# Reordering the instruction streams of VectorE, TensorE and ScalarE in the routing stage of an attention and mixture-of-experts kernel

## What was changed

The three streams of `tail` are put in another order. TensorE transposes lot 0 first, and gates, transpositions and projections alternate more finely; VectorE chooses and settles round 0 before it takes up lot 5, and takes up each later lot's sums only after the one before has been inverted; ScalarE does root and normalisation of lots 5 and 6 ahead of the copies of lot 4 and of the conversion of the first expert weights. A counter of lots moves from `invert` to `gather`, which the new order needs; it adds no instruction. No instruction is added or taken away.

```diff
@@ class Statistics
         nc.vector.tensor_scalar_add(g.sd[:, 1, lot], g.mv[:, lot, 1], EPS).then_inc(self.squared, 1)
+        self.lots += 1
 
     def invert(self, i, lot):
-        self.lots += 1
@@ scalar
             copy_lot(0)
+            copy_lot(1)
             root(4)
-            copy_lot(1)
+            normalise(4)
+            copy_lot(2)
             root(5)
-            normalise(4)
+            copy_lot(3)
+            normalise(5)
+            root(6)
+            normalise(6)
             act.wait_ge(g.in_w1, 16)
             for c in range(PIECES):
                 nc.scalar.copy(piece(g.w1_part[0], c), piece(g.w1_first, c)).then_inc(g.w1_hi, 1)
-            copy_lot(2)
-            copy_lot(3)
-            normalise(5)
-            root(6)
             copy_lot(4)
-            normalise(6)
             copy_lot(5)
+            root(7)
             act.wait_ge(g.in_w2, 16)
             for c in range(PIECES):
                 nc.scalar.copy(piece(g.w2_part[0], c), piece(g.w2_first, c)).then_inc(g.w2_hi, 1)
             copy_lot(6)
-            root(7)
             copy_lot(7)
@@ vector
+            def first_part(i):
+                part.add(i, products, taken)
+                part.gather(i, lot(i))
+
             part.add(4, products, taken)
             part.gather(4, lot(4))
-            invert(4)
-            part.add(5, products, taken)
             dve.wait_ge(s_par, 64)
             then(nc.vector.tensor_add(bias[:, 2, :], bias[:, 0, :], bias[:, 1, :]))
-            part.gather(5, lot(5))
+            invert_last(nc, dve, g, CHUNKS - 1)
+            choose(0)
+            invert(4)
             scale_second_heads(nc, dve, g, 2)
-            invert_last(nc, dve, g, CHUNKS - 1)
+            settle(0)
+            first_part(5)
             modulate(4)
-            choose(0)
-            part.add(6, products, taken)
-            part.gather(6, lot(6))
-            settle(0)
-            scale_second_heads(nc, dve, g, 3)
             invert(5)
             choose(1)
+            scale_second_heads(nc, dve, g, 3)
+            first_part(6)
+            settle(1)
+            modulate(5)
             invert(6)
-            modulate(5)
-            settle(1)
-            part.add(7, products, taken)
-            part.gather(7, lot(7))
+            first_part(7)
             modulate(6)
             choose(2)
             part.invert(7, lot(7))
+            part.modulated(7)
             settle(2)
-            part.modulated(7)
             choose(3)
@@ tensor
+            turn_lot(0)
             project(4, 0)
-            project(4, 1)
-            turn_lot(0)
-            project(5, 0)
-            turn_lot(1)
-            project(5, 1)
             pe.wait_ge(s_par, 64)
             pe.wait_ge(s_set, 5)
             gate_lot(0)
+            turn_lot(1)
+            project(4, 1)
             gate_lot(1)
             turn_lot(2)
+            project(5, 0)
+            gate_lot(2)
+            rank(0)
+            turn_lot(3)
+            project(5, 1)
+            gate_lot(3)
             project(6, 0)
             project(6, 1)
-            turn_lot(3)
-            rank(0)
-            gate_lot(2)
-            gate_lot(3)
+            rank(1)
+            turn_lot(4)
             project(7, 0)
-            turn_lot(4)
-            rank(1)
+            gate_lot(4)
             project(7, 1)
             turn_lot(5)
-            gate_lot(4)
             gate_lot(5)
             turn_lot(6)
             rank(2)
```

## What the kernel has to compute

```python
h = layernorm(x) * (1 + ca) + sa
x = x + ga * attention(h)
h = layernorm(x) * (1 + cb) + sb
top = argmax(h @ gate_w.T + gate_b + expert_bias)
for e in range(8):
    y = relu(h @ w1[e] + b1[e]) @ w2[e] + b2[e]
    out += (top == e) * y
x = x + gb * out
```

## Baseline

| | us |
|---|---|
| median of 3 runs | 1911.85 |
| lowest, highest | 1909.93, 1919.9 |
| the profiled execution's own time | 1919.9 |
| its span | 1918.2 |
| `tail`, from its first to its last instruction | about 1540.9 to 1615.4 |

### Its profile

The page is one execution under the profiler, slowest core; times in us unless marked ns, Lnnn a source line. Parts: engine busy times, 40 slices in busy tenths (PEclk is TensorE's granted clock), DMA queues, the critical chain, the costliest instruction groups (busy, mean ns, idle before and its releaser), DMA issues. The chain is left out here.

```text
span 1918.2 us, 38667 instructions
## 1 busy us (share of the span) xinstructions
PE 1810.2 (94%) x15410; PEld 908.2 (47%) x15410; DVE 1663.7 (87%) x1797; ACT 1419.5 (74%) x2642; POOL 573.8 (30%) x412
## 2 busy tenths in 40 slices
PE   7976999999999999999999999999999984999996
PEld 4542333333333333333333333333333374999996
DVE  6769699999999999999999999999996574888885
ACT  1330688888888888888888888888888631877774
POOL 1115311151225115113311621421182025344442
PEclk8985699999999999999999999999999985999998
DMA  5765011241141233115114211511114553888872
GB/s 192 231 158 130 1 71 47 70 90 47 47 102 60 68 65 75 47 65 97 63 53 77 62 58 60 108 53 47 48 50 159 180 186 114 270 273 265 266 239 61
DMA packets 143428, 208.84 MB, mean 109 GB/s; under 512 B 42954, under 2 KB 88557, under 8 KB 141456
## 3 DMA queue, kind: packets, MB, share of 16 engines
q1 hardware_dynamic: 130992, 179.18, 32.4%
q0 software_dynamic: 7904, 18.80, 3.6%
q10 hardware_dynamic: 4352, 8.39, 1.2%
HBM read 123.15 MB, written 73.45 MB: 102 GB/s over the span
## 5 line engine op out<-in xcount | busy, mean ns | idle before, releaser
L1244 DVE TENSOR_REDUCE att_mx<-att_PM 128x2 f32<-128x1024 f32 x1024 | 1245.5, 1225 | 77.8 <-PE att_PM L1101 71.1
L1212 ACT ACTIVATE att_probs<-att_PS 128x512 f32<-128x512 f32 x2048 | 1112.6, 596 | 197.9 <-PE att_PS L1088 160.1
L1134 PE MATMUL att_PV<-att_probs,att_VU 128*32 128x256 f32 x8192 | 659.2, 394 | 7.7 <-ACT keep_sums L1233 6.2
L1088 PE MATMUL att_PS<-att_QE,K 50*128 50x512 f32 x2048 | 537.2, 500 | 2.0 <-ACT att_probs L1212 1.8
L1101 PE MATMUL att_PM<-K,QM 50*128 50x512 f32 x2048 | 441.1, 415 | 21.9 <-DVE att_mx L1244 15.0
L1088 PEld LDWEIGHTS att_PS<-att_QE,K 50*128 50x128 f32 x2048 | 204.0, 185 | 436.7 <-ACT att_probs L1212 413.7
L1134 PEld LDWEIGHTS att_PV<-att_probs,att_VU 128*32 128x32 f32 x8192 | 163.0, 108 | 371.1 <-issue 205.4
L978 POOL CAST att_mh<-att_m 128x16 fp32r<-128x16 f32 x32 | 6.3, 198 | 814.5 <-DVE att_m L1251 814.5
L1101 PEld LDWEIGHTS att_PM<-K,QM 50*128 50x128 f32 x2048 | 207.4, 192 | 44.4 <-DVE att_mx L1244 36.5
L575 POOL TENSOR_TENSOR QM<-QS,QM 16x1024 fp32r<-16x1024 f32 x62 | 146.6, 2365 | 8.5 <-POOL QM L994 6.1
L566 POOL TENSOR_TENSOR K<-KS,K 16x4096 fp32r<-16x4096 f32 x14 | 125.2, 8942 | 1.8 <-POOL K L1005 1.3
(11 more groups left out here) (212 smaller groups left out, 1645.0 us busy)
## 6 DMA issues: line engine op xcount, KB each, us to landing
H<-in_w SPq DMA_DIRECT2D x44, 1024.0 KB
routed_rows<-att_filling SPq DMA_DIRECT2D x32, 1088.0 KB, 4.3
att_QE<-QM SPq DMA_DIRECT2D x32, 512.0 KB, 3.0
QS<-qkT SPq DMA_DIRECT2D x186, 64.0 KB, 2.4
KS<-qkT SPq DMA_DIRECT2D x42, 256.0 KB, 9.1
qkT<-KS ACTq DMA_DIRECT2D x16, 512.0 KB, 5.3
all_X<-routed_rows SPq DMA_DIRECT2D x23, 258.0 KB
all_X<-in_x SPq DMA_DIRECT2D x4, 1024.0 KB, 9.9
```

The source lines that it names most:

```text
L1088: nc.tensor.matmul(PS[score_bank(i)][:], K[r % BODY // CHUNKS][rows, ab, kt * P:(kt + 1) * P], QE[r % 2][rows, ab, :], start=True, stop=Tr ...
L1134: last = nc.tensor.matmul(PV[32 * h:32 * h + VW, cols], VU[r // CHUNKS % 2][:, j, h, :], probs[:, j % SLOTS, h, cols], start=j == 0 and ha ...
L1212: nc.scalar.activation(probs[:, kt % SLOTS, h, :], PS[score_bank(i)][:], ACT.Exp).then_inc(exps, 1)
L1244: nc.vector.reduce_max(mx[:, r % 2, at:at + 2, kc], PM[bank][:], AX).then_inc(maxima, 1)
```

## On the chip

The kernel now needs 1.1% more time.

The changed kernel takes 1932.24 us (median of 5 runs, 1930.0 to 1941.73) against 1911.85 us before: 1.0107 times as long, 95% interval 1.0083 to 1.0132, some 20 us slower. The forecast was 10 us slower.

What follows compares the result with a forecast made beforehand. GpSimd's last 16 scatters, released by `settle(2)`, were taken to bound the routing stage. The chain through lot 6's variance put their start at about 1605 instead of 1594.99, 10 us later: 1921 us, between 1911 and 1930.

Steps and rivals of the forecast that it cites:

- the move of `settle(2)`: End of routing stage: GpSimd's 16 scatters start at about 1605 instead of 1594.99, 10 us later, and the experts shift equally.
- The chain behind lot 6's variance: Routing stage, from `normalise(6)` through lot 4's gate, `project(7, 1)` and `choose(2)` to `settle(2)`: forecast at 30 us.
- Lot 4's sums: On VectorE: some 5 us later than 1546.36, since lot 4's second projection stands behind the first gate and a transposition.
- The alternative with 5 us of loss: On TensorE: at full clock the gate and projection take half as long, and the loss is about 5 us, not 10.
- lot 6's variance: On VectorE: the variance, at 1564.34 before, put at about 1575, 34 us after the stage's start.
- the step that round 0 is settled earlier: First scatters on GpSimd: round 0 settled at about 1560 instead of 1565, only widening GpSimd's later gap.
- strongest rival: VectorE before `choose(2)`: part of 9.34 us idleness is a DMA-queue stall; about 1905 us; faster by over 0.5% given 0.08.
- the rival's condition: The stall before `choose(2)` goes and ScalarE's chain runs 5 us shorter than added up, so `settle(2)` comes early.

## Looking back

### Why the forecast had the direction right and half of the size

**The main cause.** The new streams make three engines wait for each other in a ring. TensorE now has the gates of lots 2, 3 and 4 ahead of projections of lots 5, 6 and 7. The copies out of PSUM that these gates need stand on ScalarE behind `normalise(4)`, behind `root(5)`, and behind `root(6)`, `normalise(6)` and the first weight conversion. Roots and normalisations wait for VectorE, and VectorE for TensorE's ranks and projections. TensorE stood 4.54, 3.45 and 8.47 us before the three gates, and worked at half its clock behind each wait. The stage grew from 73.5 to 93.7 us, the kernel by 20 us. With only those copies moved ahead, and the new order of TensorE and VectorE kept, the stage took 72.2 us and the kernel 0.9996 times the time of before (0.9984 to 1.0008). With lot 4's alone moved it took 84.6 us, with lots 2 and 3's alone 81.5 us: 9.1 and 12.3 us, together 21.4.

**Which engine's order did it.** For lots 2 and 3 it is not ScalarE's. Their copies stood behind `normalise(4)` and `root(5)` in the kernel before too, and cost TensorE nothing, since their gates came behind the projections of lot 6: the copies of lot 2 began at 1558.38, the gates at 1562.39. For lot 4 ScalarE's change has a part: `normalise(6)` now stands ahead of its copies, and the weight conversion has moved to right ahead of them. ScalarE's new order in the old kernel cost 6.7 us of stage (80.2 us, ratio 1.0033). TensorE waited 4.92 us there for heads that VectorE scales behind the shift of lot 4, a wait that the changed kernel doesn't have, so the 6.7 can't be taken as a third of the 20. The new order of TensorE and VectorE with ScalarE's old one was not run. By the streams it couldn't: the copies of lot 2 would stand behind `root(5)`, which waits for lot 5's sums, these for `settle(0)`, that for the ranks, and the ranks for the gate of lot 2, which needs those copies. The Trainium skill, page "TensorE: Matmul & The Clock Gate", in the table at its head, calls the queues of ScalarE, VectorE and GpSimd strict FIFOs. The trace agrees: the transposes of lot 4 were issued at 1575.25, with 1.04 us of work, and their copy ran at 1585.86, behind `normalise(6)` at 1582.00 and the conversion at 1583.98.

**What sets the end.** The forecast took GpSimd's 16 scatters, released by `settle(2)`, as the end of the stage and the move of `settle(2)` as the loss. That held: first to last of them took 19.4 us before and 19.0 after, and their start moved from 54.1 to 74.7 us. With `settle(2)` put ahead of `modulated(7)` again the start came 2.1 us and the end 1.7 us earlier, in one execution.

**The chain behind lot 6's variance.** It was forecast at 30 us, through `normalise(6)`, the conversion, the copies and gate of lot 4, a projection at half clock, `modulate(6)`, `choose(2)` and `settle(2)`, and took 29.7 us; each of its blocks took what the forecast had for it within some tenths. Lot 4's sums, forecast 5 us later, came 5.7 us later. The alternative with 5 us of loss, the gate and the projection of lots 4 and 7 at full clock, did not come about: they took 3.58 and 3.76 us at a granted clock of 0.50.

**The term that was mis-sized: lot 6's variance.** It was put 34 us after the stage's start and came at 45.0, and so the forecast time, 1921 us, was 11 us short of the measured 1932.24. The 34 us was given without a sum. First, a wait was passed over. The forecast named `root(5)`, which holds the copies of lot 3, but not the lines above it: the copies of lot 2 stand behind `normalise(4)`, which waits for `choose(0)` and `invert(4)` on VectorE. The gate of lot 2 waited 4.54 us, and with it the ranks, `settle(0)` and the projections behind. So the step that round 0 is settled earlier failed too: its first scatter, forecast at about 20 us, came at 26.9, against 25.4 before. Second, the half clock was counted only for the gate and the last projection behind lot 6's variance, not ahead of it. There TensorE had 0.50 behind its waits, and the gate of lot 3 with the projections of lot 6 took 10.1 us; with the copies of lots 2 and 3 moved ahead the same took 5.6 us, and lot 6's variance came at 32.7 us. So the early copies gave 12.3 us, of which the two waits are 8.0, and the rest is of the size of what these two pieces of work lose by the half clock, 4.5. The Trainium skill, page "TensorE: Matmul & The Clock Gate", in its part on the HAM clock gate, says that the throttled clock is the default and activity releases it; by that rule a wait can cost more than its length. The trace agrees: 0.50 in the 6 us from 1566, behind a wait of 3.45 us.

**The other side.** The forecast named as its strongest rival that VectorE's 9.34 us of idleness before `choose(2)` might be a stall of full DMA queues that goes away. In the changed kernel this idleness is indeed gone, since the wait for the projection of lot 7 (11.15 us) stands ahead of it. But spreading the stores in the old kernel did not win it back: `choose(2)` came 49.6 us after the start against 48.4, and the time was 1.0013 of before (0.9995 to 1.003). Part of the 9.34 us was no data dependence that the profile shows. TensorE's last gate of lot 5 ended at 1585.4 and `choose(2)` started at 1589.25; with the stores spread it followed that gate at once, but ScalarE's waits before the copies of lot 5 grew from 4.72 and 2.94 us to 7.68 and 5.07, and the gate came later. So the rival's condition, that the stall goes and the time with it, was not met, and what the stall is stays open.

### What to carry to other kernels

When streams are reordered, write down for each engine what stands ahead of each short instruction that another engine waits for (here a copy of 0.5 us out of PSUM), every line and not only the worst one; a wait passed over early repeats in all that follows. Copies that feed TensorE go ahead of roots and normalisations that themselves wait for VectorE: three moved pairs of copies were worth 21.5 us here. And count a wait of TensorE at more than its length where the work behind it would otherwise have full clock: here two waits of 8.0 us together cost 12.3. When a gate is put ahead of a projection, look at the copy that it needs even if no line of ScalarE's changed.

### What the runs showed of the hardware

TensorE's work behind each of the three waits ran at a granted clock of 0.50: the gate of lot 4 and the projection behind it took 3.58 and 3.76 us after a wait of 8.47 us, and 1.85 and 1.97 us at a granted clock of 1.00, without that wait.

ScalarE idles before the two copies of lot 5 though the profile shows their inputs as ready: 4.72 and 2.94 us in the kernel before, 7.11 and 4.39 with ScalarE's new order alone, 7.68 and 5.07 with the stores spread. All but the 2.94 are put down as remote, and that one to a gate of TensorE. The DMA share was 1.0 in the wait of 4.72 us and about 0.3 in that of 5.07. No loading of instructions shows there: from 1570 to 1590 in the kernel before, and from 1565 to 1585 with the stores spread, the only DMA queues that moved anything were those of the stores and of the scatters. In the five kernels with TensorE's new order, ScalarE's waits at the same copies end with a transpose of TensorE or with ScalarE's own work. What releases the others wasn't found.
